# One casting gather of 12288 columns for a tile's expert weights, in place of gathers of 8192 and 4096

**Profiler page.** How to read it: one execution, slowest core, us unless ns; L and a number is a source line. 1 busy time by engine, 2 the same in 40 slices (tenths; PEclk the granted TensorE clock), 3 DMA queues, 4 the chain that set the end, 5 groups by cost and what they waited for, 6 DMA issues and landing times.

```text
span 2846.5 us, 31191 instructions; the slowest of 8 cores (2759.4 to 2846.5 us)
## 1 busy us (share of the span) xinstructions
PE 1853.5 (65%) x9930; PEld 896.2 (31%) x9930; DVE 967.9 (34%) x1757; ACT 521.0 (18%) x834; POOL 791.2 (28%) x798
## 2 busy tenths in 40 slices
PE   0578865898999897513333478967767777768700
PEld 0333332443444343201222233323333333334300
DVE  1584311221222121286345775311211112112156
ACT  0501111221222121122112500111111212112200
POOL 2000132454555454100000000034444444445300
PEclk9989976777778777655555589988988999889855
DMA  9105289998889989877100103299898899895688
GB/s 215 53 1 88 42 173 180 206 191 179 179 181 191 186 177 183 199 264 195 28 1 12 49 1 60 41 167 189 173 189 172 179 196 187 165 179 127 148 282 315
DMA packets 128365, 422.79 MB, mean 149 GB/s; under 512 B 60867, under 2 KB 60995, under 8 KB 110290
## 3 DMA queue, kind: packets, MB, share of 16 engines
q0 software_dynamic: 102288, 328.51, 58.9%
q1 hardware_dynamic: 25922, 92.28, 9.3%
HBM read 1361.18 MB, written 117.44 MB: 519 GB/s over the span
## 4 chain that ended last, share of the span: by engine, by line
PE 37%; DMA 33%; DVE 16%; issue 7%; another core or an unknown queue 2%; ACT 2%; POOL 2%; DVEq 1%; SPq 0%; ACTq 0%; POOLq 0%
DMA xln<-xln_d,rowi 19%; DMA xg<-xln_d,rowi 9%; PE pgu L342 7%; PE pd L317 7%; PE pgu L333 7%; DVE x_sb L774 4%; DMA wT<-pout_d 4%; PE pd L279 4%; PE pgu L263 3%; PE pgu L253 2%; PE pt L294 2%; DMA xln_d<-xln 1%; PE px L303 1%; DVE bnscr L466 1%
## 5 line engine op out<-in xcount | busy, mean ns | idle before, releaser
L991 POOL DMA_INDIRECT wT<-wch,idxwi x288 | 287.9, 1000 | 592.2 <-PE pt L294 219.4
L983 POOL DMA_INDIRECT xln<-xln_d,rowi x128 | 129.7, 1013 | 845.2 <-issue 444.0
L317 PE MATMUL pd<-wT,hfm 128*128 128x512 bf16 x1152 | 334.4, 443 | 13.1 <-DVE hfm L747 10.7
L333 PE MATMUL pgu<-wT,xgT 128*128 128x512 bf16 x1152 | 311.1, 419 | 37.5 <-DVE xgT L739 31.4
L747 DVE COPY hfm<-px 128x512 bf16<-128x512 bf16 x192 | 81.5, 424 | 725.2 <-PE px L303 453.9
L342 PE MATMUL pgu<-wT,xgT 128*128 128x512 bf16 x1152 | 300.3, 408 | 0.0
L760 DVE TENSOR_TENSOR sG<-pgu,sG 128x512 bf16<-128x512 f32 x192 | 132.7, 691 | 326.3 <-PE pgu L342 290.8
L739 DVE COPY xgT<-pt 128x1024 bf16<-128x1024 bf16 x192 | 131.2, 683 | 306.6 <-PE pt L294 294.2
L294 PE MATMUL pt<-ident,xln 128*128 128x128 bf16 x1024 | 90.1, 240 | 214.8 <-DMA xln<-xln_d,rowi 208.8
L900 ACT COPY spool<-pd 128x512 f32<-128x512 f32 x192 | 112.1, 586 | 526.6 <-PE pd L317 512.5
L900 ACT COPY xfm<-pd 128x512 f32<-128x512 f32 x192 | 112.1, 586 | 508.0 <-PE pd L317 475.6
(11 more groups left out here) (174 smaller groups left out, 2033.1 us busy)
## 6 DMA issues: line engine op xcount, KB each, us to landing
wT<-pout_d SPq DMA_DIRECT2D x32, 2048.0 KB, 9.6
wT<-wsh POOLq DMA_DIRECT2D x4, 3072.0 KB, 32.9
x_sb<-x SPq DMA_DIRECT2D x4, 2048.0 KB, 23.8
xln_d<-xln SPq DMA_DIRECT2D x32, 256.0 KB, 2.1
y<-x_sb SPq DMA_DIRECT2D x16, 512.0 KB, 11.0
wT<-wch,idxwi POOLq DMA_INDIRECT x288
xln<-xln_d,rowi POOLq DMA_INDIRECT x128
xfm<-wch,idxwi POOLq DMA_INDIRECT x96
```

What stands on the lines that cost most here:

```text
L317: i_ = te.matmul(pD[h2][:, 0:512], hT[k % 2][:, 128 * c:128 * (c + 1)], wL[b][:, o:o + 512], start=(c == 0), stop=(c == IC - 1))
L333: i_ = te.matmul(pGU[k % 2][:, 0:512], xT[:, 128 * kk:128 * (kk + 1)], wL[b][:, 512 * kk:512 * (kk + 1)], start=(kk == 0), stop=(kk == KC ...
L991: g.indirect_dma_start(out=wL[b][:, WCOL[part][0]:WCOL[part][1]], out_offset=None, in_=wch[part], in_offset=IndirectOffsetOnAxis(idxwi[:, ...
```

**Starting point.**

- median of 3 runs: 2846.12 us (2834.02 to 2896.82)
- the profiled execution's own time: 2848.11 us
- span of the profiled core: 2846.5 us
- TensorE matmul busy: 1853.5 us (65%)
- VectorE / ScalarE / GpSimd busy: 967.9 / 521.0 / 791.2 us
- chain that ended last: TensorE 37%, DMA 33%, VectorE 16%
- queue 0 (gathers and scatters): 102288 packets, 328.51 MB

**Task.**

```python
x = x + 0.5 * ffn(layernorm(x))          # x: 8 x 2048 x 1024, f32
x = x + attention(layernorm(x))          # one causal head of 128
x = x + 0.5 * ffn(layernorm(x))          # the same weights again

def ffn(h):                              # 32 experts of 1024 -> 512 -> 1024
    topk_idx, topk_w = route(h)          # 4 experts per token, from 2 of 4 groups
    e_out = down_w[e] @ (silu(gate_w[e] @ h) * (up_w[e] @ h))
    mixed = sum of topk_w * e_out over the token's 4 experts
    return mixed + shared_expert(h)      # inner size 1024
```

**Change tried.** The weights lie in one array of 12288 columns. One gather fills a buffer and signals one semaphore; the down product no longer waits for a semaphore of its own. In the loop the gather for tile m+3 is issued after the down product of m-1, behind the token rows of m+4.

```diff
-WCOL = ((0, 8192), (8192, 12288))
...
-    wch = [nc.dram_tensor(f"wch{c}", [NR * 128, hi - lo], F32, kind="ExternalInput").ap()
-           for c, (lo, hi) in enumerate(WCOL)]
+    wall_in = nc.dram_tensor("wall", [NR * 128, 12288], F32, kind="ExternalInput").ap()
...
         te.wait_ge(S["sp_ht"], J + 1)
-        te.wait_ge(S[f"sp_wd{b}"], 16 * (PL * inv + k // NL + 1))
...
-    def pool_sp_w(g, k, bound, part):
+    def pool_sp_w(g, k, bound):
         b = k % NL
         j = PL * b + k // NL
         g.indirect_dma_start(
-            out=wL[b][:, WCOL[part][0]:WCOL[part][1]], out_offset=None, in_=wch[part],
+            out=wL[b], out_offset=None, in_=wall_in,
             in_offset=IndirectOffsetOnAxis(idxwi[:, j:j + 1], 0),
-            bounds_check=bound["wc"],
-            oob_is_err=False).then_inc(S[f"sp_w{'gd'[part]}{b}"], 16)
+            bounds_check=bound["wc"], oob_is_err=False).then_inc(S[f"sp_wg{b}"], 16)
...
-            pool_sp_w(g, k, bound, 0)
-            pool_sp_w(g, k, bound, 1)
+            pool_sp_w(g, k, bound)
         pool_sp_x(g, inv, XB, bound)
         for m in range(NSCHED):
             J = NSCHED * inv + m
             if m + NL < NSCHED:
-                g.wait_ge(S["sp_u"], J + 1)
-                pool_sp_w(g, m + NL, bound, 0)
                 pool_sp_x(g, inv, m + NL, bound)
             if m >= 1:
                 if m - 1 + NL < NSCHED:
                     g.wait_ge(S["sp_d"], 2 * J)
-                    pool_sp_w(g, m - 1 + NL, bound, 1)
+                    pool_sp_w(g, m - 1 + NL, bound)
                 pool_sp_out(g, inv, m - 1, bound)
```

More of the change, by code:

```diff
@@ L42 @@
     "sp_wg0", "sp_wg1", "sp_wg2", "sp_wg3",
-    "sp_wd0", "sp_wd1", "sp_wd2", "sp_wd3",
     "sp_g", "sp_u", "sp_act", "sp_mul", "sp_th", "sp_ht", "sp_d", "sp_ev",
@@ L1144 @@
     }
-    for c, (lo, hi) in enumerate(WCOL):
-        common[f"wch{c}"] = wall[:, :, lo:hi].reshape(NR * 128, hi - lo)
+    common["wall"] = wall.reshape(NR * 128, 12288)
     common = {k: np.ascontiguousarray(v) for k, v in common.items()}
```

**Outcome.** Change in run time: +9.1%.

The changed kernel took 3105.24 us (median of 4 runs, 3080.24 to 3154.84) against 2842.16 us for the kernel before in the same session: a ratio of 1.0907, 95% interval 1.0817 to 1.0997. It is slower, as forecast, but by 263 us instead of 120, and outside the range.

What follows compares the result with a forecast made beforehand. It took TensorE's waits for weight loads in the two sparse stages, with transfers nearly full, as what counts. About 180 us of net stalls less about 60 for empty gathers and earlier tokens gave +120 us: 2960 us, range 2845 to 3085.

Steps and rivals of the forecast that it cites:

- the stall per load: Sparse stages: an isolated load stalls TensorE some 6 us, about 2.5 us net of old waits, 180 us over 72 loads.
- a credit of 60 us: Sparse stages: about 60 us taken off the loss for dropped empty gathers and earlier tokens.
- Loads, not tokens, are what TensorE waits for: Sparse stages: token-row waits, 208.8 and 80.7 us, are really for weights, as token gathers queue behind gate and up gathers.
- two tiles of lead: Sparse stages: weights asked for after the down product, about 14 us before the gate product; load about 20 us with tokens and results.
- The way to the other side: Sparse stages: transfers alone set the stage, later issue stays hidden, dropped empty gathers save time: 2790 us; faster by over 2%: 0.12.

**Why the prediction had the sign right and the size wrong.**

The main cause of the measured outcome: with one gather and one signal, the first product of a tile waits for the down weights that it does not read, and the gather can only be asked for when the last reader of the old weights is done. Two kernels that rebuild the change step by step show what each costs. With two gathers kept but both asked for after the down product, and the tokens put ahead, the kernel took 2995.09 us; with the tokens put ahead alone it took 2862.92 us: 132 us for the late ask. With the gate product made to wait for both of those late gathers it took 3106.01 us: another 111 us for waiting on the whole load. The changed kernel took 3105.24 us and the kernel before 2842.16 us; the order of tokens and weights is about half a per cent (ratio 1.0053).

The prediction had this mechanism and mis-sized it. The step that failed is the stall per load: it put some 6 us for a load, 2.5 us net, 180 us in all. On core 5, which is read here before and after, the waits were 10.3 us each and the net loss 262 us. Two smaller steps failed as well, a credit of 60 us that did not come and a clock that the sum left out.

Point by point:

- *Loads, not tokens, are what TensorE waits for.* Right. The kernel before showed waits for token rows at the transposes. With the tokens queued first, 265 us of waits of core 5 stood at the gate product's weights and 84 us at the tokens, against 7 and 403 before. A wait is named after the last thing to land, and that was a small transfer behind a large one.
- *The late ask leaves two tiles of lead, about 14 us, and an isolated load stalls TensorE some 6 us.* The mechanism was right, the size was off. The tile of 7.1 us was read from core 3, whose matmuls ran below the full clock (granted clock 0.81 from 901 to 922 us, 2.10 us for a group of eight). Where the clock is granted in full a group takes 1.73 us in the chain and a tile 5.85, so two tiles are 11.7 us and not 14. In the changed kernel a load asked for at 930.24 landed 20.14 us later, while TensorE was ready after 10.9 us and stood for 9.46. Over core 5 there were 63 waits of 10.3 us. The load of about 20 us was well estimated for one that stands alone; the lead was not.
- *About 2.5 us net per load over 72 loads, so 180 us.* This is the term that failed most, by 82 us. On core 5 there were 63 long waits of 6.4 us before and 63 of 10.3 us after; the sum of all waits for gathers grew from 410 to 672 us, by 262 us or 3.8 us for each of 69 loads. The count of 72 was a little high, since queue 0 also carries 13.7 MB of weights for the shared expert, the projections and the router (the direct transfers that GpSimd issues on the page before); without them 68 loads remain on core 3 and 69 on core 5. The old waits that were set against the new came from core 3 alone, 294 us against 410 on core 5. That error worked the other way, as smaller old waits make the loss larger; and even by them, 294 us over 72 loads are 4.1 us, and 6 less 4.1 leaves 1.9, not 2.5.
- *What the sum left out: the clock.* Behind the long waits of this trace TensorE starts slow. After the 9.46 us wait the granted clock was 0.50, which is 1.2 GHz, and the eight gate matmuls took 3.57 us; groups without a wait took 1.89 us in the same records. Matmul busy time on core 5 rose by 41 us (1758.8 to 1800.3) for the same 9930 matmuls. Most of this cost was there before and only moved: gate products rose from 375.6 to 468.2 us, while down products, which came soon after the old waits at the transposes, fell from 432.0 to 365.6. The Trainium skill, page "TensorE: Matmul & The Clock Gate", section "HAM oscillation — how this bites in real kernels", describes this pattern, a wait for a transfer between groups of matmuls after which the next group starts cold; this trace agrees, with the 3.57 us.
- *Minus about 60 us for empty gathers and earlier tokens.* Wrong. The prediction's 30 to 60 us of transfer time for the empty gathers rested on no row. The kernel with two late gathers and both waits has all of them, 102288 packets on queue 0 against 74640, and takes 3106.01 us (ratio 1.0912) against 3105.24 (1.0907); a price above some 42 us would show. In transfer time they are 14 us on core 5 (52.3% of 3090.2 us against 51.6% of 3104.5). The likely reason why they do not cost more is that the queue runs dry between loads: the share of busy transfers on core 5 fell from 0.86 and 0.90 to 0.79 and 0.70 in two stretches of the first sparse stage, and it is 0.77 and 0.74 with the empty gathers kept. Tokens placed earlier won nothing either: alone they cost half a per cent.
- *The way to the other side, transfers that alone set the stage.* Wrong, by the same shares: a full queue before the change was partly the result of asking early. Once the ask is late, the queue empties and TensorE waits.

On core 5 the three errors, 82 us for the stall, 60 for the credit and 41 for the clock, are the whole distance between the 120 us forecast and the 303 us that waits and matmuls grew there. On the metric the loss was 263 us, because core 5 was not the slowest core before.

The page "DMA: Bandwidth & Descriptors" of the Trainium skill, section "Why a DMA increments its semaphore by 16 and not by 1", says that only the full count means that all data has landed. So one gather has one moment at which any of it may be used. No run here looks at a partial count. What this case does price is the wait for the whole load, at 111 us with two gathers and an added wait, and at 96 us between a single gather and two when both are asked for early (the single one there with a down product that reads other, resident data).

How far the two halves add up: 15 us for the order of tokens, 132 for the late ask and 111 for the whole load make 258 us, against 263 measured. That they meet within 5 us is luck: by the intervals of the runs the 132 is uncertain by some 38 us and the 111 by some 50. On core 5 of the profiled executions the same three steps are 16, 160 and 118 us of 308. The late ask costs the same 132 us with the single gather: with the down product reading resident data instead of the gathered weights, so that the ask could be moved, it took 3091.06 us late and 2959.40 us early.

**What to carry to other kernels.**

A gather joined from parts inherits the latest release of its buffer and the earliest use of its data, so before joining two loads, subtract on the timeline: the first use of any part, less the last read of any part, against the time of the whole load. Take the length of a tile from a core at full clock, because a core below it makes the lead look longer (here 7.1 us a tile against 5.85) and the old waits smaller (294 us against 410). If transfers are near 90% busy, do not take them for the limit before asking whether the queue would stay full with a later ask. Whether one gather could be had without the loss, with a fifth buffer that lets it be asked for earlier, no run tried; the wait for the whole load would remain.

**What the runs showed of the hardware that was not expected.**

- Gathers whose rows are all out of bounds still put packets on the queue (the 192 gathers that the change removes are 27648 packets, 17712 of them from the 123 that carried nothing), but with 192 more gathers and the same waits the kernel took 3106.01 us against 3105.24: no price beyond the scatter of some 42 us, with transfers 70 to 79% busy. What they cost in a full queue no run shows.
- Rows of 12288 columns in one gather and rows of 8192 and 4096 in two land the load at about the same time as far as TensorE's waits can tell, once the gate product waits for both parts: 63 waits of 10.3 us and 63 of 10.0 us on the same core.
